# Attribute sums of the message layers: fp32 products against split f32r products with the bias in their rows

### What is the reference?

```python
for i in range(NUM_LAYERS):                       # 3 layers
    msg = jnp.concatenate([x[src], edge_features], axis=-1)   # 512 + 64 wide
    msg = msg @ Ws[i] + bs[i]
    agg = jax.ops.segment_sum(msg, tgt, num_segments=n)
    x = relu(_layer_norm(x + agg, gammas[i], betas[i]))
```

### Which lines change?

The 64 attribute sums A and the weights W are split into high and low f32r parts, and the parts are stacked in the 128 partitions, with degree and bias rows among them, so that two f32r products take the place of the fp32 one: ea_both (high sums over low sums) with the high weights twice, and ea_deg (high sums, and the degree's parts) with the low weights and the bias's parts. TensorE forms the attribute sums twice, in output partitions 0 to 63 and 64 to 127. The degrees are no longer formed there but later, ahead of the GCN block, in 64 output partitions. VectorE subtracts the high from the exact sums at the end of its work ahead of the second feed-forward product, for which TensorE now waits. ScalarE and VectorE split the weights and degrees in the GCN block; GpSimd zeroes the weights' tile behind its last gathers, and the weights are loaded in six transfers.

```diff
+        ea_both = sb("ea_both", [P, N], f32r)
+        but_high = sb("but_high", [P, 1])
...
+        ea_deg = w1c_hi
+        we_raw = WA[:, 3, 0:LAYERS * D].rearrange("p (l d) -> p l d", d=D)
+        we_high = w2_hi[:, 0:LAYERS, :]
+        we_low = w2_lo[:, 0:LAYERS, :]
+        we_now = WA_r[:, 3, 0:LAYERS * D].rearrange("p (l d) -> p l d", d=D)
...  # SyncE
-            for l in range(LAYERS):
-                eng.dma_start(we_flat[0:DE, l * D:(l + 1) * D], ins["L3_gnn_Ws"][l, D:D + DE, :]).then_inc(s["we_in"], 16)
-                eng.dma_start(we_flat[DE:DE + 1, l * D:(l + 1) * D], ins["L3_gnn_bs"][l:l + 1, :]).then_inc(s["we_in"], 16)
+            attribute_weights = ins["L3_gnn_Ws"][:, D:D + DE, :].rearrange("l p d -> p l d")
+            for at in (0, DE):
+                eng.dma_start(we_raw[at:at + DE, :, :], attribute_weights).then_inc(s["we_in"], 16)
+            eng.wait_ge(s["consts"], 8)
+            eng.dma_start(we_parts[0:DE, :, :], attribute_weights).then_inc(s["we_in"], 16)
+            for at in (DE, DE + 1, DE + 32):
+                eng.dma_start(we_parts[at:at + 1, :, :], ins["L3_gnn_bs"].rearrange("(a l) d -> a l d", a=1)
+                              ).then_inc(s["we_in"], 16)
...  # GpSimd, behind the last gathers
+            eng.wait_ge(s["preB"], T)
+            eng.memset(we_parts[:, :, :], 0.0).then_inc(s["consts"], 1)
...  # ScalarE, end of attention
-                    eng.activation(EAT[:, :], bank[6][0:DE + 1, :], ACT.Copy).then_inc(s["eat_taken"], 1)
+                    eng.activation(ea_both[:, :], bank[6][:, :], ACT.Copy).then_inc(s["eat_taken"], 1)
...  # ScalarE, ahead of and in the GCN block
             end_block(LN_C, LN_IN2, 2)
+            eng.activation(ea_deg[0:DE, :], ea_both[0:DE, :].bitcast(f32), ACT.Copy).then_inc(s["eat_taken"], 1)
+            eng.wait_ge(s["eat_ready"], 2)
+            eng.activation(ea_deg[DE:P, :], bank[2][DE:P, :], ACT.Copy).then_inc(s["eat_taken"], 1)
             high_weights((2,))
...
+            eng.wait_ge(s["we_in"], 96)
+            eng.activation(we_high, we_raw, ACT.Copy).then_inc(s["hi_done"], 1)
+            eng.wait_ge(s["hi_done"], 3 * NT + FT + LAYERS * NT + NT + 1)
+            eng.activation(we_now, we_parts[:, :, :], ACT.Copy).then_inc(s["hi_done"], 1)
...  # TensorE, end of attention
-            eng.matmul(bank[6][0:DE, :], ident[:, 0:DE], ea_sums[:, :], start=True, stop=False)
-            eng.matmul(bank[6][0:DE, :], ident[:, DE:P], ea_sums[:, :], start=False, stop=True)
-            for c in range(NT):
-                mm = eng.matmul(bank[6][DE:DE + 1, :], ones[:, 0:1], CT[:, c, :], start=(c == 0), stop=(c == NT - 1))
+            for half in (0, DE):
+                for at in (0, DE):
+                    mm = eng.matmul(bank[6][at:at + DE, :], ident[:, half:half + DE], ea_sums[:, :],
+                                    start=(half == 0), stop=(half == DE))
             mm.then_inc(s["eat_ready"], 1)
...  # TensorE, ahead of the second feed-forward product
-            eng.wait_ge(s["eat_taken"], 1)
+            eng.wait_ge(s["eat_low"], 1)
...  # TensorE, behind W4
+            for t in range(NT):
+                mm = eng.matmul(bank[2][DE:P, t * P:(t + 1) * P], deg[:, t:t + 1].to_broadcast([P, DE]), ident[:, :],
+                                start=(t == 0), stop=(t == NT - 1), skip_group_check=True)
+            mm.then_inc(s["eat_ready"], 1)
...  # TensorE, message layers
-                    eng.matmul(bank[4 + t][:, :], EAT[:, at], we_flat[:, bass.ds(l * D, D)], start=True, stop=False)
+                    for sums, weights in ((ea_both, we_high), (ea_deg, we_low)):
+                        eng.matmul(bank[4 + t][:, :], sums[:, at],
+                                   weights[:, bass.ds(l, 1), :].rearrange("p a d -> p (a d)"),
+                                   start=sums is ea_both, stop=False)
...  # VectorE, behind b2_rows, ahead of the sums of the second feed-forward product
+            eng.wait_ge(s["eat_taken"], 1)
+            eng.tensor_tensor(ea_both[DE:P, :], bank[6][DE:P, :], ea_both[DE:P, :].bitcast(f32), ALU.subtract
+                              ).then_inc(s["eat_low"], 1)
...  # VectorE, in the GCN block, behind t2
+            eng.wait_ge(s["eat_taken"], 3)
+            eng.tensor_tensor(ea_deg[DE + 32:P, :], bank[2][DE + 32:P, :], ea_deg[DE + 32:P, :].bitcast(f32), ALU.subtract
+                              ).then_inc(s["eat_low"], 1)
+            eng.wait_ge(s["hi_done"], 3 * NT + FT + LAYERS * NT + NT + 2)
+            eng.scalar_tensor_tensor(we_low, we_now.bitcast(f32), but_high[:, 0:1], we_parts[:, :, :], ALU.mult, ALU.add
+                                     ).then_inc(s["eat_low"], 1)
```

More of the change, by code:

```diff
@@ L78, in gnn_stack_kernel @@
         CT = sb("CT", [P, NT, N])
-        ea_sums = sb("ea_sums", [P, N])
-        EAT = ea_sums[0:DE + 1, :]
+        with ExitStack() as a:
+            ea_sums = sb("ea_sums", [P, N], to=a)
+        ea_both = sb("ea_both", [P, N], f32r)
+        but_high = sb("but_high", [P, 1])
         deg = sb("deg", [P, NT])
@@ L100, in gnn_stack_kernel @@
             sums_c = sb("sums_c", [P, 4, N], i32, to=a)
+        with ExitStack() as a:
+            sb("w2_hi_below", [P, NT * D], to=a)
+            we_parts = sb("we_parts", [P, LAYERS, D], to=a)
         w2_hi = sb("w2_hi", [P, NT, D], f32r)
@@ L111, in gnn_stack_kernel @@
         G = WA[:, 0:2, :].rearrange("p s (j d) -> p (s j) d", d=D)
-        we_flat = WA[0:DE + 1, 3, :]
         CT_i = CT.bitcast(i32)
+        ea_deg = w1c_hi
[3 more added lines that the diff above has]
+        we_now = WA_r[:, 3, 0:LAYERS * D].rearrange("p (l d) -> p l d", d=D)
         def slot(k):
@@ L190, in gnn_stack_kernel @@
             s_ready s_masked s_max s_sub s_exp s_sum s_log s_rec att_ready av_done av_taken
-            eat_ready eat_taken hb_done wo_ready y1_ready y_scaled ff_hi ff_lo ff1_ready ff1_taken ff2_ready y2_ready
+            eat_ready eat_taken eat_low hb_done wo_ready y1_ready y_scaled ff_hi ff_lo ff1_ready ff1_taken ff2_ready y2_ready
             x1_ready
@@ L1109, in _ @@
             eng.wait_ge(s["lo_done"], 3 * NT + FT + LAYERS * NT + NT)
-            eng.wait_ge(s["we_in"], 32 * LAYERS)
+            eng.wait_ge(s["eat_low"], 3)
             with eng.Fori(0, LAYERS) as l:
@@ L1338, in end_block @@
                         shift(after, t - 2 * d)
+            eng.tensor_scalar(but_high[:, :], ident[:, DE:DE + 1], ident[:, DE + 32:DE + 33], -1.0, ALU.add, ALU.add)
             eng.wait_ge(s["hT_ready"], NT)
```

### What did one profiled run look like?

How to read it: one execution, slowest core, us unless ns; L and a number is a source line. 1 busy time by engine, 2 the same in 40 slices (tenths; PEclk the granted TensorE clock), 3 DMA queues, 4 the chain that set the end, 5 groups by cost and what they waited for, 6 DMA issues and landing times.

```text
span 812.9 us, 13240 instructions
## 1 busy us (share of the span) xinstructions
PE 756.1 (93%) x3669; PEld 567.1 (70%) x3670; DVE 613.2 (75%) x1120; ACT 425.5 (52%) x841; POOL 286.2 (35%) x290
## 2 busy tenths in 40 slices
PE   6889888899899997999999999999999997879996
PEld 5667776564357446888888888888888643837774
DVE  7898778997646417999999999999999437435567
ACT  3444112341533117888888888878888335332340
POOL 2311101001320167766666566666540005520120
PEclk9899999999999999999999999999999989569999
DMA  9521304004000368866656555565541100000001
GB/s 242 196 102 73 125 1 180 28 2 143 27 0 2 140 163 213 195 173 174 175 110 129 114 124 117 122 122 122 117 90 27 53 1 20 1 0 1 0 0 52
DMA packets 41674, 74.73 MB, mean 92 GB/s; under 512 B 12723, under 2 KB 17227, under 8 KB 41262
## 3 DMA queue, kind: packets, MB, share of 16 engines
q0 software_dynamic: 18352, 46.24, 24.8%
q1 hardware_dynamic: 23294, 28.13, 11.0%
HBM read 66.75 MB, written 7.60 MB: 91 GB/s over the span
## 4 chain that ended last, share of the span: by engine, by line
PE 76%; DVE 14%; ACT 4%; issue 3%; DMA 1%; POOL 0%; DVEq 0%; ACTq 0%; SPq 0%; POOLq 0%
PE banks L709 9%; PE banks L985 7%; PE banks L972 7%; PE banks L974 7%; PE banks L973 7%; PE banks L738 4%; PE banks L715 4%; PE banks L717 4%; PE banks L716 4%; PE banks L950 3%; PE banks L991 2%; PE banks L967 2%; PE banks L955 2%; PE banks L956 2%; DVE smx L1284 2%
## 5 line engine op out<-in xcount | busy, mean ns | idle before, releaser
L406 POOL DMA_INDIRECT WA<-dst_table,idx_now x68 | 113.7, 1671 | 20.7 <-issue 20.7
L972 PE MATMUL banks<-w_hi,h_hi 128*128 128x512 f32 x272 | 107.7, 396 | 0.0
L973 PE MATMUL banks<-w_lo,h_hi 128*128 128x512 f32 x272 | 107.6, 396 | 0.0
L974 PE MATMUL banks<-w_hi,h_lo 128*128 128x512 f32 x272 | 107.6, 395 | 0.0
L397 POOL DMA_INDIRECT WA<-src_table,idx_now x68 | 75.7, 1113 | 36.9 <-POOL idx_now L393 26.4
L985 PEld LDWEIGHTS banks<-oh,mB 128*128 128x128 f32 x600 | 77.5, 192 | 7.3 <-issue 1.5
L985 PE MATMUL banks<-oh,mB 128*128 x600 | 74.5, 269 | 0.9 <-issue 0.9
L1421 DVE SCALAR_TENSOR_TENSOR mB<-uB,banks 128x512 f32<-128x512 f32 x68 | 46.8, 688 | 22.7 <-ACT uB L622 21.5
L617 ACT ACTIVATE eA<-banks 128x512 f32<-128x512 f32 x68 | 40.6, 597 | 39.8 <-PE banks L956 39.2
L973 PEld LDWEIGHTS banks<-w_lo,h_hi 128*128 128x128 f32 x272 | 51.3, 189 | 12.5
L974 PEld LDWEIGHTS banks<-w_hi,h_lo 128*128 128x128 f32 x272 | 51.2, 188 | 12.3
(11 more groups left out here) (258 smaller groups left out, 1835.4 us busy)
## 6 DMA issues: line engine op xcount, KB each, us to landing
WA<-in_L_gnn_W SPq DMA_DIRECT2D x6, 1024.0 KB, 6.8
eaT<-eaT_dram SPq DMA_DIRECT2D x34, 128.0 KB, 2.4
WA<-in_L_gnn_W POOLq DMA_DIRECT2D x4, 1024.0 KB, 10.1
eaT_dram<-eaT_out SPq DMA_DIRECT2D x3, 1280.0 KB, 4.5
WA<-in_L_gnn_Ws SPq DMA_DIRECT2D x3, 1024.0 KB, 5.4
WA<-in_edge_attr SPq DMA_DIRECT2D x2, 768.0 KB, 10.3
WA<-src_table,idx_now POOLq DMA_INDIRECT x68, 3.5
WA<-dst_table,idx_now POOLq DMA_INDIRECT x68, 4.8
```

The source lines that it names most:

```text
L406: eng.indirect_dma_start(out=G[:, 2 * k + j, :], out_offset=None, in_=dst_table, in_offset=bass.IndirectOffsetOnAxis(ap=idx_now[:, k, 2 + ...
L972: eng.matmul(to, hi, w2_hi[:, c, :], start=False, stop=False)
L973: eng.matmul(to, hi, w2_lo[:, c, :], start=False, stop=False)
L974: mm = eng.matmul(to, lo, w2_hi[:, c, :], start=False, stop=(c == NT - 1))
```

### How long did it take before?

| what | value |
|---|---|
| time, median of 3 runs | 816.11 us (815.06 to 817.02) |
| profiled execution, own time | 814.43 us |
| its span | 812.9 us |
| TensorE busy | 756.1 us (93%) |
| VectorE busy | 613.2 us (75%) |
| ScalarE busy | 425.5 us (52%) |
| GpSimd busy | 286.2 us (35%) |
| chain that ended last | PE 76%, DVE 14%, ACT 4%, issue 3% |
| granted TensorE clock, mean of the span | 0.962 |

### Did it help?

Run time stayed within half a per cent, up by 0.4%.

| | before | after |
|---|---|---|
| median of 16 runs | 816.06 us (814.21 to 818.28) | 819.15 us (816.89 to 820.52) |
| ratio, 95% interval | | 1.004 (1.003 to 1.0049) |
| span of the profiled execution | 812.9 us | 818.6 us |
| TensorE busy | 756.1 us | 754.8 us |
| VectorE busy | 613.2 us | 619.4 us |

The kernel became slower by 0.4%, about 3 us.

What follows compares the result with a forecast made beforehand. TensorE's instruction order was taken to bound the kernel nearly everywhere the change acts. Terms -3.5, -3.5, +5.0 and +0.3 sum to -1.7 us; with a clock drop given about one half, the forecast was 815.0 us, 812.6 to 818.0.

Steps and rivals of the forecast that it cites:

- The far case: Ahead of the second feed-forward product: TensorE's clock drops, +2.4 us, and column halves overlap less well, +1.8 more: 818.6 us.
- Message layers: Three message layers: two f32r products replace one fp32 product, saving 0.39 us per tile over nine tiles, -3.5 us.
- The sums at the end of attention: End of attention: four degree products go, four overlapping attribute sums take about 1.8 us; about -3.5 us.
- The stop of TensorE until VectorE's subtraction ends: Ahead of the second feed-forward product: TensorE could start at 238.5 but waits for VectorE until 243.4, +5.0 us.
- The fall of the clock behind the stop: Second feed-forward product: clock drops to 1.2 GHz, next dozen products at 0.43 instead of 0.23, +2.4 us; chance about one half.
- The rest: New ScalarE copies, zeroing, weight splits and degree products fall into time where other work sets the end; +0.3 us allowed.

### Why was the prediction wrong?

The main cause of the slowdown is the place of one subtraction of VectorE. It makes the low part of the attribute sums and was put at the end of VectorE's queue ahead of the second feed-forward product, one of whose accumulator banks held the sums. So TensorE stood idle for 4.98 us, fell to the lower of its two clock levels (granted clock 0.64 from 240 to 244 us), and ran the next products at 0.43 us instead of 0.23. With the subtraction moved to where VectorE was idle, the same kernel took 812.24 us, faster than before by 0.5%; where it was, 819.15 us. With a wait of 4.30 us put at the same place into the kernel before, and nothing else changed, that kernel took 822.46 us in place of 815.74. The kernel's text shows a second way out, which no run tried: TensorE waits ahead of all four node tiles, but only the third one's sum uses that bank, some 11 us later (an estimate from two tiles of 24 products at 0.23 us each).

The prediction said 815.0 us (812.6 to 818.0) and thought faster about as likely as no change; the time was 819.15 us, slower than before by 0.4%. The step that failed is what it allowed for TensorE's clock: a fall behind the stop counted at a chance of one half, and none behind the shorter sums, whose saving it took whole. Both falls came, at 1.8 and 1.7 us by the rows. The first alone would have left the time in the range: the prediction's sum with its own full price for it is 816.8 us. The second fall, 1.4 us of small works beside other engines and 0.5 us in the message layers took it out. The far case that the prediction named, 818.6 us, is close to the measured time by luck: a part of it was that the halves of the sums would not overlap, and they did.

Its terms:

- **Message layers, forecast -3.5 us for nine tiles at 0.39: right in mechanism, half a microsecond too much.** Two f32r products take 0.47 us where the fp32 product took 0.86. From the first product of the layers to the start of VectorE's tail the time went from 69.35 to 66.36 us, 3.0 less. What did not hold is that in layers 0 and 1 all four tiles count in full: VectorE and GpSimd hand over the next layer's tiles every 3.96 us, and in the kernel before the last of the four was ready at 760.78 us, 1.3 us ahead of the product that needs it. TensorE now saves 1.2 us on the three tiles up to there and arrives as the tile is handed over; in each of two layers one product takes 0.50 us in place of 0.23.
- **The sums at the end of attention, forecast -3.5 us: right for the products, wrong for the path.** Four products in alternating column halves overlapped and took 1.89 us, and the whole stretch 3.5 us less than before. That they would overlap was read from the attend products of the same form. The Trainium skill says so too (TensorEngine Tiling (Array Packing), Theoretical Speedup: up to twofold for a dimension of at most 64), and this trace agrees: 1.89 us for four products, where two of them one behind the other took 1.86 us before. But with 3.5 us of products gone ahead of three short gaps (1.58, 0.80 and 0.75 us), the clock fell (granted clock 0.87 and 0.70 in the next two stretches of four microseconds, 1.00 before), and the first feed-forward product took 29.45 instead of 27.73 us. With the gaps filled by products that nothing reads it took 27.73 again. The prediction took the saving for whole; 1.7 us of it were lost.
- **The stop of TensorE until VectorE's subtraction ends, forecast +5.0 us: right.** It was 4.98 us.
- **The fall of the clock behind the stop, given a chance of one half at +2.4 us: it came, at less than that price.** It fell in each of the three profiles in which TensorE stood idle there, by the rows at a cost of 1.8 us in the changed kernel; with the stop filled by useless products the kernel was 2.3 us faster by the ratios. The forecast had entered only a part of this cost.
- **The rest (copies, zeroing, weight splits, degree products), forecast +0.3 us: too small.** GpSimd's zeroing doubled the idle time of TensorE ahead of the last scatter (0.85 to 1.75 us), since VectorE's clamp took 1.28 us beside it instead of 0.43; with the zeroing later both were as before. And four small operations of VectorE on the GCN block's path took 2.56 us instead of 1.73. ScalarE's two new copies ahead of the last weights' split (1.2 us) put off GpSimd's subtractions by about as much, so that two of the four ran beside them (1.13 and 1.30 us) where one did before (1.30). That this is the reason is read from the overlap in the trace; no run tried it.

The terms as measured add up: -3.0 -3.5 +1.7 +5.0 +1.8 +0.9 +0.8 = +3.7 us, where the medians say 3.1 and the ratio's interval 2.4 to 4.0. The terms are the message layers, the sums, the clock behind the sums, the stop, the clock behind the stop, the zeroing and the four small operations. The prediction's own sum was -1.7 us. Of the 5.4 between them 1.8 is the fall of the clock that it had named, 1.7 the fall that it had not, 1.4 the small works beside other engines beyond the 0.3 allowed, and 0.5 the tiles of the message layers that TensorE reaches too early.

### What carries over to other kernels?

When a small result is needed much later but lies in a buffer that someone else wants soon, its last reader decides: put that read at the first idle time of its engine, not at the end of its queue (here 7.6 us by the ratios). Price a stop of TensorE with the clock behind it, and look at the gaps behind any stretch of products that you shorten: what kept the clock up may be what you take out. Before counting a saving over all tiles, measure how much earlier the next stage's inputs are there; here the last one was 1.3 us ahead, a saving of 1.2 us used that up, and 0.27 us a layer was lost.

### What was not expected of the hardware?

Gaps that left the clock alone in one kernel let it fall in another that differs by the work ahead of them. Behind 5.40 us of sums and degrees the stretch with idle times of 1.58, 0.79 and 0.74 us was granted a clock of 1.00 throughout; behind 1.89 us of sums nearly the same idle times (1.58, 0.80 and 0.75) came with 0.87 and 0.70 in the two stretches of four microseconds from 204 to 212 us. It fell so in all four profiles with the shorter sums and unfilled gaps.

A zeroing by GpSimd of 1.60 us, which reads nothing, held up a VectorE operation with one input: the clamp began at 647.70, inside the zeroing, and ended at 648.98, 0.28 us after the zeroing's end at 648.70. The Trainium skill (SBUF — State Buffer, Who interferes with whom) says that VectorE in a two-port mode and GpSimd exclude each other for whole instructions, and counts such an operation among those that can enter that mode; this trace agrees, with 1.28 us in place of 0.43. That the clamp was in that mode, no run here shows.
